# Top-k attention and the token stage behind it: half of the tokens enter the stage inside the attention's last steps

## The chip, the cores and the metric

The kernel runs on 8 cores of one Trainium2 chip at once. Each core has five engines with instruction streams of their own: TensorE (PE, matrix products; its weight loads are shown as PEld), VectorE (DVE), ScalarE (ACT), GpSimd (POOL) and SyncE (SP, which here only issues transfers). They are put in step by semaphores. The metric is the device time of the slowest core, in microseconds (us), as the median of several runs.

## The reference

The input is 2 batches of 1024 tokens with 256 channels, 154 context rows a batch, and a conditioning vector a batch that gives shifts, scales and gates. Four transformer layers follow each other, L0 to L3, in float32, with 16 heads of 16 channels. The part of interest is the end of L1:

```python
# L1, second half
h = _ln(x) * (1 + sc_mca) + sh_mca
q = h @ w_q + b_q;  k, v = split(ctx @ w_kv + b_kv)
scores = einsum('bqhd,bkhd->bhqk', q, k) / sqrt(16)     # 1024 x 154 a head
top_s, top_i = top_k(scores, 16)                        # the 16 largest of 154
o = softmax(top_s) @ v[top_i]
x = x + (o @ w_co + b_co) * g_mca
h = _ln(x) * (1 + sc_mlp) + sh_mlp
u = h @ w_m1 + b_m1                                     # 256 -> 2048
a, b = u[..., :1024], u[..., 1024:]
x = x + (silu(a) * b @ w_m2 + b_m2) * g_mlp             # 1024 -> 256
```

Then comes L2, a normalised cross attention whose queries are computed from this x.

## The kernel before, in words

Cores 0 to 3 work on one batch, 4 to 7 on the other; up to L2 every core of a batch computes all 1024 tokens, and in L3 it keeps 256 of them. The program is a chain of eight token stages (TOKEN_STAGES) with seven attentions between them (ATTENTION: self, cross, window, topk, cross, self, cross). A token stage holds what works token by token: the output projection of the attention before, the residual, a layer norm, an MLP where there is one, a second norm, and the queries for the attention that follows. The tokens of a stage go in two chunks of 512 (four tiles of 128 tokens each).

Every engine's program is written out by hand, in the order in which it runs. For the token stages this order comes from the class TokenOrder, which lists phases (proj, residual, spread, up, down, residual, spread, q) and lets chunk 1 follow one phase behind chunk 0; it also numbers every use of the four PSUM banks that take the results (`lin`, used in turn as `n % 4`), and the buffers. "spread" is the turn of the normalised rows, so that channels stand on partitions: transposes on TensorE (L694), a copy with scale and shift on ScalarE (L795). "up" is the first layer of the MLP, 16 tiles of 128 hidden channels by 512 tokens, each of two products over 128 channels (L754; in float32 the profile counts two matmul instructions for each, so four a tile). Tiles come in pairs: the first of a pair goes through Silu on ScalarE into gate_half (L827), the second through one VectorE operation that adds its bias and multiplies it with gate_half, into h. "proj" and "down" are products into 128 x 256 tiles (L730), which VectorE adds to x (L905) with statistics for the norm; GpSimd takes the inverse square root by a power (L654), VectorE normalises (L925). GpSimd also adds the second layer's bias to x ahead of time (L639 in pool_add_bias).

The top-k attention (pe_topk, act_topk, dve_topk and a loop in pool_attention) runs 8 halves p (4 units of 4 heads, by 2 chunks) of 8 steps k, so 64 steps n = 8p + k; halves 0 to 3 belong to chunk 0, 4 to 7 to chunk 1. A step covers two heads and 128 tokens: TensorE computes scores (L1608) two steps ahead; VectorE strikes the 16 largest scores of each row out (L1947 to L1961); ScalarE takes exponentials of all scores (L1776) and of those left after the strike (L1785); GpSimd subtracts the one from the other (L1285), so that the 16 weights remain; TensorE turns the weights (L1625 for the first 128 of the 154 columns, L1626 for the other 26); each second step ScalarE copies the turned weights (L1794) and their rest (L1802), and TensorE multiplies them with the values (L1638, L1641). The outputs of a half are turned once raw (L1560), divided by their sums on VectorE (L1841), turned back (L1568) and copied into o_t (L1694), some steps into the next halves.

Weights of later stages are loaded by SyncE's queue in halves p that WEIGHTS_DURING names, and the projection and second-layer weights are multiplied with their gates on GpSimd (pool_gating) in the steps before the last two of the loop.

## Time and profile before

| what | us |
|---|---|
| median of 3 runs | 1051.05 (1050.06 to 1052.72) |
| the profiled execution | 1050.84 |
| its span on the slowest core (core 1) | 1048.7 |
| the spans of its eight cores | 1039.1 to 1048.7 |
| TensorE busy | 881.5 (84%) |
| VectorE busy | 649.9 (62%) |
| ScalarE busy | 537.2 (51%) |
| GpSimd busy | 260.0 (25%) |

Busy shares are means over the whole span; the stages have different limits, so the views by stretch are what to read. In all views a time is counted from the span's start, and L followed by a number is a line of the kernel. The top-k attention runs from about 547 to about 704 us, and the token stage behind it (token stage 4) from there to about 850. The "granted clock" is TensorE's clock as a share of full speed: 1.00 stands for 2.4 GHz, 0.50 for 1.2 GHz, and a number between them is a mean over a stretch.

### The profile page before, as it was taken

What the parts mean: (1) busy time and instruction counts of PE and PEld (TensorE: products, weight loads), DVE (VectorE), ACT (ScalarE), POOL (GpSimd) and SP (SyncE); (2) the same over time, 40 slices, a digit from 0 to 9 for tenths busy, and PEclk for the clock granted to TensorE, in tenths of its full rate; (3) what the DMA queues carried; (4) which work ended last, traced back from release to release, by engine and by line L of the source; (5) the groups of instructions that cost most, each with busy time, mean ns of one, the idle gap of its engine ahead of it and who ended that gap; (6) DMA issues with size and microseconds to landing.
All of it is one profiled execution on the core that took longest, in us unless ns stands there. A gap on an engine that the chain in (4) does not pass through costs nothing.

```text
span 1048.7 us, 15803 instructions; the slowest of 8 cores (1039.1 to 1048.7 us)
## 1 busy us (share of the span) xinstructions
PE 881.5 (84%) x5152; PEld 437.9 (42%) x5152; DVE 649.9 (62%) x1916; ACT 537.2 (51%) x942; POOL 260.0 (25%) x324
## 2 busy tenths in 40 slices
PE   3889999999978889996777868789998798899577
PEld 1542222222242346655553434445646234434335
DVE  5998888888066641174569999955223765684231
ACT  1535666666833652153747878762122365347242
POOL 4513804500021421042025334633001121210021
PEclk9988999999996999995995666659999699889768
DMA  8456102000026300057122520000001410740110
GB/s 251 155 135 170 26 17 86 16 1 1 1 77 166 93 21 1 1 165 176 33 71 82 161 80 2 1 1 1 1 0 48 124 48 13 183 138 2 41 36 11
DMA packets 42232, 69.12 MB, mean 66 GB/s; under 512 B 10398, under 2 KB 30630, under 8 KB 41382
## 3 DMA queue, kind: packets, MB, share of 16 engines
q1 hardware_dynamic: 41530, 67.95, 23.2%
q8 instruction: 42, 0.69, 0.3%
q14 instruction: 40, 0.33, 0.1%
q10 hardware_dynamic: 620, 0.15, 0.1%
HBM read 51.54 MB, written 14.61 MB: 63 GB/s over the span
## 4 chain that ended last, share of the span: by engine, by line
PE 50%; DVE 25%; issue 10%; ACT 6%; DMA 4%; SPq 3%; POOL 2%; ACTq 0%; DVEq 0%; POOLq 0%
PE ps L754 9%; PE ps L730 8%; PE ps L1319 7%; PE ps L1393 6%; DVE work L1868 5%; DVE work L1871 3%; PE ps L1431 3%; PE ps L766 3%; PE ps L1354 3%; DVE work L1947 2%; DVE work L1953 2%; PE ps L1324 2%; SPq L1088 2%; PE ps L1402 1%; ACT work L1732 1%
## 5 line engine op out<-in xcount | busy, mean ns | idle before, releaser
L1732 ACT ACTIVATE work<-ps 128x1024 f32<-128x1024 f32 (+1 forms) x232 | 226.0, 984 | 159.4 <-PE ps L1354 56.3
L1868 DVE TENSOR_REDUCE work<-ps 128x1 f32<-128x512 f32 x320 | 206.0, 686 | 45.2 <-PE ps L1319 42.8
L1319 PE MATMUL ps<-work 96*128 96x512 bf16 x320 | 130.6, 416 | 15.8 <-DVE work L1868 8.2
L654 POOL TENSOR_TENSOR work<-work,minus_half 128x2 f32<-128x2 f32 (+1 forms) x36 | 27.1, 755 | 416.6 <-DVE work L879 416.6
L754 PE MATMUL ps<-work,weights 128*128 128x512 f32 (+1 forms) x224 | 91.8, 570 | 2.7 <-ACT work L795 2.7
L1871 DVE TENSOR_REDUCE work<-ps 128x2 f32<-128x308 f32 x144 | 62.5, 475 | 46.0 <-PE ps L1324 44.0
L1319 PEld LDWEIGHTS ps<-work 96*128 96x128 bf16 x320 | 31.0, 98 | 138.9 <-DVE work L1868 126.9
L905 DVE TENSOR_TENSOR x<-x,ps 128x512 f32<-128x512 f32 (+1 forms) x34 | 21.7, 638 | 94.9 <-PE ps L730 94.6
L1354 PE MATMUL ps<-work 98*128 98x512 bf16 x256 | 77.2, 385 | 1.0 <-ACT work L1732 0.7
L1841 DVE RECIPROCAL work<-ps 128x16 f32<-128x16 f32 (+1 forms) x48 | 11.7, 244 | 101.8 <-PE ps L1560 101.8
L766 PE MATMUL ps<-work,weights 128*128 128x512 f32 (+1 forms) x144 | 65.9, 609 | 9.6 <-ACT work L795 7.3
L1285 POOL TENSOR_TENSOR work<-work 128x308 f32<-128x308 f32 x64 | 53.5, 836 | 80.3 <-ACT work L1785 74.9
L1393 PE MATMUL ps<-work,v_ones 128*32 128x512 f32 x512 | 68.2, 604 | 0.4 <-ACT work L1732 0.4
L730 PE MATMUL ps<-weights,work 128*128 128x256 f32 x288 | 63.5, 381 | 2.5 <-ACTq L836 1.4
L645 POOL TENSOR_TENSOR work<-work 128x512 bf16<-128x512 f32 (+1 forms) x36 | 46.5, 1293 | 75.3 <-DVE work L867 75.3
L754 PEld LDWEIGHTS ps<-work,weights 128*128 128x128 f32 x224 | 43.3, 195 | 48.6 <-issue 46.7
L1324 PE MATMUL ps<-work 96*128 96x154 bf16 (+1 forms) x288 | 45.1, 270 | 19.1 <-DVE work L1871 5.6
L795 ACT ACTIVATE work<-ps,mod 128x512 f32<-128x512 f32 (+1 forms) x30 | 21.3, 763 | 76.0 <-PE ps L694 76.0
L730 PEld LDWEIGHTS ps<-weights,work 128*128 128x128 f32 x288 | 54.3, 190 | 12.2 <-ACTq L836 2.8
L1608 PE MATMUL ps<-work 96*128 96x154 bf16 x128 | 24.8, 292 | 36.0 <-ACT work L1776 35.7
L1776 ACT ACTIVATE work<-ps,work 128x154 f32<-128x154 f32 x128 | 42.7, 385 | 21.1 <-DVE work L1953 20.8
L1694 ACT ACTIVATE o_t<-ps,small 64x256 f32<-64x256 f32 (+1 forms) x96 | 43.3, 451 | 19.6 <-PE ps L1568 18.2
(142 smaller groups left out, 1567.3 us busy)
## 6 DMA issues: line engine op xcount, KB each, us to landing
q_parts<-work SPq DMA_DIRECT2D x20, 384.0 KB, 2.7
work<-q_parts SPq DMA_DIRECT2D x37, 192.0 KB, 3.4
work<-q_parts SPq DMA_DIRECT2D x37, 128.0 KB, 3.2
k_parts<-work SPq DMA_DIRECT2D x12, 384.0 KB, 2.9
work<-k_parts SPq DMA_DIRECT2D x24, 192.0 KB, 3.7
work<-k_parts SPq DMA_DIRECT2D x24, 128.0 KB, 3.4
work<-q_parts SPq DMA_DIRECT2D x37, 64.0 KB, 3.1
weights<-in_L_xcond_w_ada SPq DMA_DIRECT2D x1, 2304.0 KB, 11.5
```

Source lines behind the costliest of these rows:

```text
L645: nc.gpsimd.tensor_tensor(third, rest, second, ALU.subtract).then_inc(lo_ready, 1)
L730: last = nc.tensor.matmul(ps[:, n % 4, at * D:(at + 1) * D], src, w[:, k, :], start=(k == 0), stop=(k == ks - 1))
L754: last = nc.tensor.matmul(ps[:, n % 4, 0:W], w[:, k, mm * P:(mm + 1) * P], xt[it["xt"] % 2][:, k, 0:W], start=(k == 0), stop=(k == KT - 1))
L766: last = nc.tensor.matmul(ps[:, n % 4, 0:wq], w[:, k, col:col + P], xt[it["xt"] % 2][:, k, 0:wq], start=(k == 0), stop=(k == KT - 1))
L1285: nc.gpsimd.tensor_tensor(tk_prob(k % 2), tk_exp(k % 2), tk_rest[k % 2], ALU.subtract).then_inc(prob_ready, 1)
L1319: last = nc.tensor.matmul(dst, qs[0:R_PAIRS, j, t * P:(t + 1) * P], k_cols(a, u, R_PAIRS, j, kh * CW, CW), start=True, stop=True)
L1324: last = nc.tensor.matmul(dst[:, b * S:(b + 1) * S], qs[0:R_MAX, j, t * P:(t + 1) * P], k_cols(a, u, R_MAX, j, 0, S), start=True, stop=True)
L1354: last = nc.tensor.matmul(dst, k_cols(a, u, R_ALL, j, kt * P, P), qs[0:R_ALL, j, :], start=True, stop=True)
L1393: last = nc.tensor.matmul(out_bank[32 * j:32 * j + 32, :], v_ones[:, kt, u * HG + j, :], pr[:, j % 2 * CW:(j % 2 + 1) * CW], start=(kt == ...
L1732: nc.scalar.activation(dst, src, ACT.Exp, scale=SCALE).then_inc(exp_done, 1)
L1868: ins_ = nc.vector.tensor_reduce(rows_max[:, j, t, kh:kh + 1], src, AX.X, ALU.max)
L1871: ins_ = nc.vector.tensor_reduce(negs[:, jp * 2:jp * 2 + 2, t], src[:, 0:2 * S].rearrange("p (a s) -> p a s", a=2), AX.X, ALU.max, negate= ...
```

## The change

The engine programs of the token stages become generators. In token stage 4 those of chunk 0's first four phases (proj, residual, spread, up) yield the step of the top-k attention at which their next piece is due, and a new class, Beside, is asked once a step, in every engine's loop, for the pieces that are due (`beside.until(n)`). Chunk 0's heads are complete after half 3, its outputs some steps later.

- Steps 41 to 44: projection of chunk 0, one token tile a step (TensorE). Behind the strikes of steps 43 and 45: its two half residuals with statistics (VectorE). Steps 44 and 46: the powers (GpSimd). Behind step 46's strike: the norm. Step 47: transposes; step 48: the two copies (ScalarE).
- From step 48 on every second step one tile of the first layer, eight tiles in all (TensorE). ScalarE takes Silu of the first of each pair at steps 49, 53, 57, 61, and copies the second with its bias at 51, 55, 59, 63; GpSimd multiplies the two (steps 52, 56, 60, and behind the loop), and adds the second layer's bias to x at 48, 50, 52, 54. This split of the pair's second tile into a copy on ScalarE and a product on GpSimd replaces the VectorE operation for both chunks.
- Behind the attention: chunk 0's other eight tiles, chunk 1's projection, chunk 0's second layer, and only then chunk 1's spread and first layer. In these phases of chunk 0 PSUM banks 2 and 3 alone take the results (`order.banks`).
- Room is made for this. The turned weights of a step go into one bank of 384 columns (256 for two heads and 128 for their rests, which are turned by matmuls of 32 columns) and are copied by ScalarE in one operation a step. Buffers of the attention move into other tiles. Weights of token stage 4 are loaded in halves 0 and 1 of the attention (before: 1 to 3), the gating moves to steps 16 and on, and the raw outputs and normalisations come a step or two earlier.

```diff
+class Beside:
+    def __init__(self, pieces):
+        self.pieces = pieces
+        self.due = next(pieces)
+    def until(self, step):
+        while self.due is not None and self.due <= step:
+            self.one()
+    def one(self):
+        self.due = next(self.pieces, None)
+
+STEP_PROJ, STEP_SPREAD, STEP_UP, STEP_LATER = 41, 47, 48, 1000
...
+            sequence = [(t - c, c) for t in range(len(phases) + CH - 1) for c in range(CH) if 0 <= t - c < len(phases)]
+            if s == BESIDE_STAGE:
+                first = [(x, 0) for x in range(BESIDE_PHASES)]
+                sequence = first + [(0, 1), (1, 1), (BESIDE_PHASES, 0)] + [x for x in sequence if x not in first + [(0, 1), (1, 1), (BESIDE_PHASES, 0)]]
...
+                        if it["beside"]:
+                            self.banks.append(2 + len(self.banks) % 2)
...
-        WEIGHTS_DURING = [{1: (0, 4)}, {2: (0, 4), 3: (5, 8)}, {}, {4: (1, 4), 5: (4, 8)}, {6: (1, 8)}, {7: (1, 4)}, {}]
+        WEIGHTS_DURING = [{1: (0, 4)}, {2: (0, 4), 3: (5, 8)}, {}, {4: (0, 2), 5: (4, 8)}, {6: (1, 8)}, {7: (1, 4)}, {}]
...
+                    if it["spec"][3] == "swiglu":
...
+                        for m in range(FT):
+                            if it["beside"]:
+                                yield STEP_UP + 4 * m + 4
...
+                            nc.gpsimd.tensor_tensor(h[hn % 2][:, m, 0:it["w"]], gate_half[ab % 2][:, 0:it["w"]], xrest[ab % 2][:, 0:it["w"]], ALU.mult)\
+                                .then_inc(h_ready, 1)
...
+                            if it["beside"]:
+                                yield STEP_UP + 4 * m + 1
                             act.wait_ge(lin_full, n + 1)
...
+                            if it["beside"]:
+                                yield STEP_UP + 4 * m + 3
+                            n += 1
+                            act.wait_ge(lin_full, n + 1)
...
+                            nc.scalar.activation(xrest[ab % 2][:, 0:W], ps[:, bank_of(n), 0:W], ACT.Identity, bias=bias_col(bname, FT + m))\
+                                .then_inc(lin_free[bank_of(n)], 1)
...
-                        ins_ = nc.vector.scalar_tensor_tensor(out=h[hn % 2][:, m, 0:W], in0=ps[:, n % 4, 0:W], scalar=bias_col(bname, FT + m),
-                                                              in1=gate_half[ab % 2][:, 0:W], op0=ALU.add, op1=ALU.mult)
...
+            for n in range(8 * HV):
+                p, k = divmod(n, 8)
+                if n + 2 < 8 * HV:
+                    scores(n + 2)
+                if n:
+                    turn(n - 1)
+                if k == 5 and p:
+                    turn_raw(pe, s, p - 1, 0)
+                if k % 2 == 0 and n >= 4:
+                    pv(*divmod(n // 2 - 2, 4))
+                if k == 7 and p:
+                    turn_norm(pe, s, p - 1)
+                beside.until(n)
...
+            for n in range(8 * HV):
+                p, k = divmod(n, 8)
+                if n:
+                    rest_exponentials(n - 1)
+                all_exponentials(n)
+                if n >= 2:
+                    turned_copy(n - 2)
+                if k == 4 and p:
+                    raw(p - 1)
+                if k == 0 and p >= 2:
+                    final(p - 2)
+                beside.until(n)
...
                     strike(p, k)
-                    if k == 7 and p:
+                    if k == 6 and p:
                         normalise(p - 1)
+                    beside.until(p * 8 + k)
...
+                    pe_beside = Beside(pe_token(pe, BESIDE_STAGE, None))
+                    turn_last_raw, turn_last_norm = pe_topk(pe, s, pe_beside)
+                    turn_last_raw()
+                    pe_beside.one()
+                    turn_last_norm()
```

The rows below are the instruction streams as the programs list them, before and after. On ScalarE, before, a step of the loop late in the attention and the beginning of the next: L1785 are the exponentials of the scores left, L1776 those of all scores, L1794 and L1802 the copies of the turned weights.

```order
L1785 ACTIVATE work1<-work3,work1 128x154 [waits top_ready]
L1785 ACTIVATE work1<-work3,work1 128x154
L1776 ACTIVATE work3<-ps,work1 128x154 [waits max_done,prob_ready,neg_top_ready]
L1776 ACTIVATE work3<-ps,work1 128x154
L1794 ACTIVATE work2<-ps 128x512 [waits pv_done,turn_full]
L1802 ACTIVATE work2<-ps 26x512 [waits pv_done,turn_full]
L1785 ACTIVATE work1<-work3,work1 128x154 [waits top_ready]
L1785 ACTIVATE work1<-work3,work1 128x154
```

The copies of the turned weights stand between the exponentials of two steps. On ScalarE after the change, step 57 and the beginning of the next read so; L1861, L1853 and L1869 are what L1785, L1776 and L1794 with L1802 were, and L914 is Silu of the first layer's tile.

```order
L1861 ACTIVATE work0<-work3 128x154 [waits top_ready]
L1861 ACTIVATE work0<-work3 128x154
L1853 ACTIVATE work3<-ps,work3 128x154 [waits max_done,prob_ready,neg_top_ready]
L1853 ACTIVATE work3<-ps,work3 128x154
L1869 ACTIVATE work0<-ps 128x384 [waits pv_done,turn_full]
L914 ACT_TABLE_LOAD [waits h_ready]
L914 ACTIVATE work1<-ps,small 128x512 [waits lin_full]
L1861 ACT_TABLE_LOAD
L1861 ACTIVATE work0<-work3 128x154 [waits top_ready]
L1861 ACTIVATE work0<-work3 128x154
```

A load of Silu's table, Silu, and a load of the exponentials' table now stand between the copy of turned weights and the next exponentials; there are four such places in the attention.

On TensorE, before, behind the last strike: L1638 and L1641 multiply weights with values, L730 is the projection of chunk 0 and L1560 and L1568 turn the last outputs.

```order
L1638 MATMUL ps<-work2,v_ctx 32x128 [waits turned_rest,turned]
L1638 MATMUL ps<-work2,v_ctx 32x128 x3
L1641 MATMUL ps<-work2,v_ctx_rest 32x128 x4
L730 MATMUL ps<-weights0,o_t 128x256 [waits lin_free0,o_ready,lin_free1,weights_gated,w_loaded0]
L730 MATMUL ps<-weights0,o_t 128x256
L1560 MATMUL ps<-ident,work4 128x128 [waits o_ready,raw_ready]
L1560 MATMUL ps<-ident,work4 128x128 x3
L730 MATMUL ps<-weights0,o_t 128x256 x2
L1568 MATMUL ps<-ident,work6 128x128 [waits norm_ready]
L1568 MATMUL ps<-ident,work6 128x128
L730 MATMUL ps<-weights0,o_t 128x256 x4
L730 MATMUL ps<-weights0,o_t 128x256 [waits lin_free3,lin_free2,o_ready]
```

The projection of chunk 0 stands around the last turns of outputs, and chunk 1's follows it. After the change the same place reads so; L1723 and L1727 are values, L1648 and L1656 the turns of outputs, L834 the first layer's tiles 8 and 9 of chunk 0, and 10 to 15 follow in the same form before chunk 1's projection (L806).

```order
L1723 MATMUL ps<-work0,v_ctx 32x128 [waits turned]
L1723 MATMUL ps<-work0,v_ctx 32x128 x3
L1727 MATMUL ps<-work0,v_ctx_rest 32x128 x4
L1648 MATMUL ps<-ident,work4 128x128 [waits o_ready,raw_ready]
L1648 MATMUL ps<-ident,work4 128x128 x3
L834 MATMUL ps<-work8,weights0 128x512 [waits lin_free2]
L834 MATMUL ps<-work8,weights0 128x512
L1656 MATMUL ps<-ident,work6 128x128 [waits norm_ready]
L1656 MATMUL ps<-ident,work6 128x128
L834 MATMUL ps<-work8,weights0 128x512 [waits lin_free3]
L834 MATMUL ps<-work8,weights0 128x512
```

The projection of chunk 0 has moved ahead into steps 41 to 44, and first-layer tiles stand where it stood, each waiting for one of two banks.

On VectorE, before, around the end of a strike in the attention: L1955 to L1961 are the last four of its operations, L1841 and L1843 the normalisation of a half's outputs, and L1947 starts the next strike.

```order
L1955 MAX work1<-work3 128x8 [waits topk_link]
L1957 MAX work1<-work3 128x8 [waits max_done]
L1959 MATCH_REPLACE work3<-work1,work3 128x154 [waits topk_link]
L1961 MATCH_REPLACE work3<-work1,work3 128x154 [waits topk_link]
L1841 RECIPROCAL work6<-ps 128x16 [waits norm_t_full,raw_t_full]
L1843 TENSOR_TENSOR work6<-ps,work6 128x256 [waits rsum_ready]
L1947 MAX work1<-ps 128x8 [waits weight_ready,max_full]
L1948 MAX work1<-ps 128x8
```

After the change, at the end of step 43's or 45's strike (its last operations L2015 and L2017) stands a half residual (L990) with its statistics (L970, L973, L975), and then the next strike (L2003).

```order
L2015 MATCH_REPLACE work3<-work3 128x154 [waits topk_link]
L2017 MATCH_REPLACE work3<-work3 128x154 [waits topk_link]
L990 TENSOR_TENSOR x<-x,ps 128x512 [waits lin_full]
L970 BN_STATS work10<-x 128x6 [waits lin_free3]
L970 BN_STATS work10<-x 128x6
L973 BN_AGGR work10<-work10 128x2 [waits dve_link]
L973 BN_AGGR work10<-work10 128x2
L975 TENSOR_SCALAR work10<-work10 128x2 [waits dve_link]
L2003 MAX work3<-ps 128x8 [waits weight_ready,max_full]
```

The residual is added to the same stream, ahead of the next strike, and waits for the projection's result (lin_full).

## Rows read from the trace of the kernel before

**Rows 1.** Stretches of core 1: us, engines' busy times, clock, DMA share, GB/s

```profile
640.00:658.00 18.00, 13.62 (x122) 7.76 (x118) 17.68 (x103) 15.11 (x42) 9.84 (x13) 0.72 0.01 2
696.00:716.00 20.00, 16.49 (x101) 11.55 (x97) 8.72 (x30) 6.23 (x14) 2.56 (x4) 0.70 0.00 1
716.00:759.00 43.00, 42.88 (x138) 25.39 (x139) 11.66 (x25) 8.69 (x12) 7.54 (x11) 1.00 0.00 1
```

**Rows 2.** Timeline of VectorE: start us, us, operation, shapes, count, [idle before <-releaser]

```profile
547.96 0.33 DVE L1947 MAX8 work<-ps 128x8 f32<-128x154 f32 x1 [3.95 <-PE ps L1608]
...
640.01 0.25 DVE L1841 RECIPROCAL work<-ps 128x16 f32<-128x16 f32 x1
...
640.63 0.32 DVE L1947 MAX8 work<-ps 128x8 f32<-128x154 f32 x1
...
642.80 0.32 DVE L1947 MAX8 work<-ps 128x8 f32<-128x154 f32 x1
...
696.29 0.25 DVE L1841 RECIPROCAL work<-ps 128x16 f32<-128x16 f32 x1
```

**Rows 3.** The chain of waits, in token stage 4: start us, us, what

```profile
715.94 27.72 PE ps L754 x64
...
744.64 14.08 PE ps L730 x64
758.72 27.48 PE ps L754 x64
```

**Rows 4.** Timeline of ScalarE, two steps late in the attention

```profile
691.11 0.67 ACT L1776 ACTIVATE work<-ps,work 128x154 f32<-128x154 f32 x2 [0.67 <-DVE work L1953]
691.67 0.60 ACT L1794 ACTIVATE work<-ps 128x512 f32<-128x512 f32 x1
692.14 0.57 ACT L1802 ACTIVATE work<-ps 26x512 f32<-26x512 f32 x1
692.62 0.72 ACT L1785 ACTIVATE work<-work 128x154 f32<-128x154 f32 x2
693.28 0.67 ACT L1776 ACTIVATE work<-ps,work 128x154 f32<-128x154 f32 x2
```

**Rows 5.** Timeline of TensorE: the last turn of raw outputs

```profile
705.74 1.06 PE L1560 MATMUL ps<-ident,work 128*128 128x128 f32 x4
```

**Rows 6.** Timeline of ScalarE: the first Silu of token stage 4

```profile
716.48 1.28 ACT L827 ACT_TABLE_LOAD   x1
717.93 0.69 ACT L827 ACTIVATE work<-ps,small 128x512 f32<-128x512 f32 x1 [0.17 <-PE ps L754]
```

**Rows 7.** Timeline of TensorE: transposes of a norm, and what follows

```profile
801.09 1.04 PE L694 MATMUL ps<-ident,work 128*128 128x128 f32 x8
803.09 3.67 PE L766 MATMUL ps<-work,weights 128*128 128x512 f32 x8 [0.96 <-ACT work L795]
```

**Rows 8.** Timeline of GpSimd: a 128x512 operation, and the weights' difference

```profile
558.97 1.16 POOL L639 TENSOR_TENSOR work<-work 128x512 f32<-128x512 f32 x1
...
641.54 0.83 POOL L1285 TENSOR_TENSOR work<-work 128x308 f32<-128x308 f32 x1 [1.87 <-ACT work L1785]
```

**Rows 9.** Timeline of VectorE: two half residuals, and a norm

```profile
708.34 0.69 DVE L905 TENSOR_TENSOR x<-x,ps 128x512 f32<-128x512 f32 x1 [0.79 <-PE ps L730]
...
710.22 0.69 DVE L905 TENSOR_TENSOR x<-x,ps 128x512 f32<-128x512 f32 x1
...
712.10 0.73 DVE L925 TENSOR_SCALAR work<-x,work 128x256 f32<-128x256 f32 x2
```

**Rows 10.** A stretch of the attention in which weights are loaded

```profile
574.00:590.00 16.00, 12.48 (x113) 6.82 (x112) 15.82 (x94) 13.29 (x37) 5.51 (x7) 0.71 0.80 236
```

**Rows 11.** Timeline of TensorE: values, and turns of weights

```profile
690.87 0.66 PE L1638 MATMUL ps<-work,v_ctx 128*32 128x128 f32 x8
...
692.26 0.42 PE L1625 MATMUL ps<-ident,work 128*128 128x128 f32 x1
692.48 0.42 PE L1626 MATMUL ps<-ident,work 128*26 128x128 f32 x1
```

More of the change, by code:

```diff
@@ L273, in __init__ @@
                     items.append(it)
+                    while len(self.banks) < n["lin"]:
+                        if it["beside"]:
+                            self.banks.append(2 + len(self.banks) % 2)
+                        else:
+                            self.banks.append((self.banks[-1] + 1) % 4 if self.banks else 0)
             gates = branch_gates(s + 1) if 0 < s < len(TOKEN_STAGES) - 1 else []
             if gates:
-                items.append(dict(kind="gates", spec=("gates",), t0=0, nt=0, w=0, lin=n["lin"], gates=gates))
+                items.append(dict(kind="gates", spec=("gates",), t0=0, nt=0, w=0, lin=n["lin"], gates=gates, beside=False, later=False))
                 n["lin"] += len(gates)
+                for _ in gates:
+                    self.banks.append((self.banks[-1] + 1) % 4)
             self.stages.append(items)
@@ L691, in spread @@
                     pe.wait_ge(xt_ready, KT * n)
+                if it["beside"]:
+                    lin = order.stages[s][0]["lin"]
+                    for k in range(KT):
+                        pe.wait_ge(lin_free[bank_of(lin + k)], use_of(lin + k) + 1)
                 for k in range(KT):
                     for t in range(it["nt"]):
-                        last = nc.tensor.transpose(ps[:, PS_SPREAD + k, t * P:(t + 1) * P],
+                        last = nc.tensor.transpose(ps[:, spread_bank(it, k), t * P:(t + 1) * P],
                                                    xn[n % 2][:, t, k * P:(k + 1) * P], ident[:, :])
@@ L900, in dve_token @@
                     for half in range(2):
+                        if it["beside"]:
+                            yield STEP_PROJ + 2 + 2 * half
                         n = it["lin"] + half
@@ L1637, in pv @@
                 for j in range(HG):
[L1638 to L1639 removed]
+                    nc.tensor.matmul(ps[32 * j:32 * j + 32, PS_OUT, cols], v_ctx[:, layer, u * HG + j, :],
+                                     turned_pair(t % 2, j // 2)[:, j % 2 * P:(j % 2 + 1) * P], start=True, stop=False)
                 for j in range(HG):
[L1641 to L1642 removed]
+                    rows = slice(64 * (j // 2), 64 * (j // 2) + 64)
@@ L1643, in pv @@
+                    last = nc.tensor.matmul(ps[32 * j:32 * j + 32, PS_OUT, cols], v_ctx_rest[rows, layer, u, j, :],
+                                            turned_pair(t % 2, j // 2)[rows, 2 * P:3 * P], start=False, stop=True)
                 last.then_inc(pv_done, 1)
-            scores(0, 0)
-            scores(0, 1)
+            scores(0)
+            scores(1)
             token_banks_free(pe, s)
-            for p in range(HV):
-                for k in range(8):
-                    if k + 2 < 8:
-                        scores(p, k + 2)
-                    elif p + 1 < HV:
-                        scores(p + 1, k + 2 - 8)
-                    if k:
-                        turn(p, k - 1)
-                    elif p:
-                        turn(p - 1, 7)
-                    if k == 5 and p:
-                        turn_raw(pe, s, p - 1, 0)
-                    if k % 2 == 0 and k >= 4:
-                        pv(p, k // 2 - 2)
-                    elif k % 2 == 0 and p:
-                        pv(p - 1, k // 2 + 2)
-                    if k == 0 and p >= 2:
-                        turn_norm(pe, s, p - 2)
@@ L1668, in pe_topk @@
+            turn(8 * HV - 1)
             pv(HV - 1, 2)
```

369 lines of the change are left out of this document (180 added, 189 removed).

## The prediction, made before the changed kernel had run

> **What bounds the kernel now.** The busy time by stretch is read first [rows 1]. In the top-k attention VectorE is busy 17.68 of 18.00 us while TensorE runs at a mean clock of 0.72; between 696 and 716 no engine is full; from 716 to 759 TensorE is busy 42.88 of 43.00 us at full clock. So there are three regimes, and the change trades time among them. The timeline of VectorE then shows the loop: one strike (the eight operations that find sixteen scores) takes 642.80 - 640.63 = 2.17 us, and a normalisation of outputs ahead of it adds 640.63 - 640.01 = 0.62 [rows 2]; 64 strikes and 7 normalisations are 143.2 us, nearly all of the 148.3 us from the first one's start at 547.96 to the last one's end at 696.29, where the last normalisation follows. The chain of waits gives the marks of the token stage [rows 3]: its first layer starts at 715.94 and takes 27.7 us, the second 14.1, and chunk 1's first layer starts at 758.72. From the last strike to that mark it is 62.4 us, and about 20 of them are the tail of the attention, projection and norm, with TensorE waiting or at half clock.
>
> ScalarE is the engine to watch. Its operations back to back [rows 4]: the pair of exponentials over all scores 0.56 us (691.11 to 691.67), the copy of the turned weights 0.47, that of their rest 0.48, the pair over the left scores 0.66. A step has one of each pair and half of each copy, 1.70 us, so it has some 0.5 us free beside 2.17.
>
> **The change part by part.**
>
> Saved behind the attention. The first chunk's projection, norm, transposes and 8 of its 16 first-layer tiles no longer stand there, and the other 8 follow at once. From the last strike: the last turns, weighted values and copy of outputs lead to the turn of the raw outputs; the copy of the turned weights no longer stands behind the norm of the previous half, but ScalarE arrives late (below). I put the ninth tile's start at 8.5 us, against 9.4 for the same turn before (it began at 705.74 behind the first projection tile [rows 5]). A tile is four matmul instructions, 27.72 / 64 = 0.433 each [rows 3], so 1.73 us at full and 3.46 at half clock; I take 2.6 for this one, to 11.1. Then the last normalised outputs, their copy, a table load of 1.28 and a Silu of 0.69 [rows 6] before its bank is free: 3.9, to 15.0. Six more tiles 10.4, the second chunk's projection 3.5 (a quarter of the second layer's 14.08, as it has 2 of its 8 products a token tile), the second layer 14.08, and transposes with a wait for their copy that were hidden before, 803.09 - 801.09 = 2.0 [rows 7]. Sum 45.0: 62.4 - 45.0 = 17.4 saved. Chunk 1's hidden layer is now finished by a copy on ScalarE and a product on GpSimd (1.16 us for this shape [rows 8]) in place of one VectorE operation, about 1.1 us later ahead of its second layer. Net 16.3; with TensorE at full clock from the start it would be 18.5, with half clock all through 14.
>
> Added to VectorE. In steps 43 to 46 it gets two half residuals with statistics, 710.22 - 708.34 = 1.88 us each, and four norm operations, 2 x 0.73 [rows 9]: 5.2 us on the bound engine. The second half's norm also waits for GpSimd's power, which stands behind the weight product of step 46; that product waits for the exponentials after the same strike: 0.72 for them [rows 4], 0.83 for the product [rows 8], as I estimate another 0.83 for the power and 0.3 for the hand-overs, less the 1.46 that VectorE spends on the first half's norm: 1.2 us. Together 6.4; 5.2 if the power comes early, 8 if the norm is slowed by GpSimd beside it.
>
> Weights. The gating of weights goes from step 44 to step 18, at about 590 us. Its loads start at about 574 as before, now without pauses between; with queries and biases they are 4.2 MB by the shapes, and at the 236 GB/s that the stretch from 574 to 590 moved [rows 10] they land near 592. GpSimd's next product is late by some 2 us; the step ahead of it hides most. I take 0.5, bounds 0 and 4. Steps 0 to 40 are else unchanged: the turned rests now come as matmuls with 32 columns in the same bank, and the one copy of 384 columns replaces two halves (0.37 by 0.47 x 3/4, for 0.475).
>
> Added to ScalarE and TensorE in steps 48 to 63. Each four steps get one Silu, one copy with bias, and two table loads, as exponentials follow and precede. ScalarE: 4 x (0.66 + 0.56 + 0.37) = 6.4, loads 2.57, Silu 0.8, copy 0.6, and 0.7 as an estimate for a half's copies of outputs: 11.1 us. VectorE needs 4 x 2.17 + 0.31 = 9.0. So ScalarE becomes the bound, 2.1 us a group. Its copy also waits for TensorE: after the exponentials that a load held up come GpSimd's product (0.83 [rows 8], 1.03 with two hand-overs, an estimate), the turn, the weighted values and then the tile. Turns at half clock are 0.22 an operation (692.26 to 692.48), the values 0.65 a set of four, two sets [rows 11]: 1.03 + 0.86 + 1.3 + 3.46 = 6.7 us at half clock, 1.03 + 0.43 + 0.65 + 1.73 = 3.9 at full, where ScalarE arrives after 0.66 + 0.56 + 1.28 = 2.5. It waits 1.4 to 4.2 us, so a group takes 12.5 to 15.3 us, more if VectorE's next strike is held as well (16.5). TensorE stands idle during each load and Silu, and with such gaps its mean clock was 0.72 [rows 1]; but it is busier now. I take 12.8, near the full-clock end: 3.8 a group, and as the last group's end is counted in the tail above, three groups: 11.4. Ahead of them the spread's two copies, an output copy and the first Silu come in two steps running and put ScalarE 4.4 us back. Together 15.8; bounds 0 (all of it in ScalarE's free time) and 27.
>
> Sum, from 1050.84 of the profiled execution (span 1048.7): + 6.4 + 0.5 + 15.8 - 16.3 = + 6.4. I forecast 1057.0; the median of the runs shown, 1051.05, is 0.2 away and changes nothing.
>
> The table loads are where a rule of the Trainium skill speaks against the change. The load starts [rows 6] where the copy before it ended and the Silu follows 0.17 us behind it, a wait for TensorE: 1.28 us is all it costs there. The Trainium skill's page "ScalarE: Activation LUTs" (section "What ACT_TABLE_LOAD costs") gives the same 1283 ns for the load but adds about 1380 ns of drain for every switch to another set, 2.66 us in all. By that page the eight loads inside the attention would cost some 21 us instead of 10, an estimate from the page's figure. The trace of before shows no such drain.
>
> **The rivals.**
>
> Faster: ScalarE's additions vanish in its free time. The place is steps 48 to 63, where it has about 0.5 us a step, 2 a group, against 3.8 new. If waits overlap better than I think, the second bound vanishes, only VectorE's 6.9 is paid and 18.5 is saved: 1050.84 - 11.6 = 1039; with half of the excess left 1045. It decides from the point where a group takes under 10.3 us. For it: TensorE's queue and the two buffers let a late step be caught up. Against: 11.1 us of ScalarE's own time a group.
>
> No change: TensorE warm, so that ScalarE's copy waits little. Groups of 11.1 to 12, entry 4.4, saved 18.5: between - 1 and + 2, 1050 to 1053.
>
> Half clock throughout: groups of 16.5 and 14 saved: 6.9 + 4.4 + 22.4 - 14 = + 20, 1071. For it: in the loop the clock was at its lower level most of the time [rows 1]. Against: TensorE would then have no gap, and from 716 to 759, without one, it had full clock.
>
> A drain with each load: 1.4 us of idle ScalarE behind the loads of six switches on the path is + 8 on the forecast, 1065.
>
> **How the numbers follow.** Forecast of a slower kernel, 1054.5 to 1062: 0.45. Drain or half clock: 0.17. No change: 0.23. Faster: 0.15. A measurement can tell about 0.3%, 3.2 us. So faster 0.15, same 0.23, slower 0.62. The likeliest case has 1054 to 1062 for itself; for 8 in 10 the range goes down into the no-change case and part of the faster one, and up into the drain: 1046 to 1068.
>
> **What would show it.** Right: in the steps with Silu VectorE's first operation of a strike waits for ScalarE, VectorE's busy share there falls under 0.8, eight table loads stand in the attention, its last strike ends 20 to 24 us later than 696.3, and chunk 1's first layer starts 43 to 47 us behind it. Wrong: strikes that keep 2.2 to 2.4 us to the end (then the faster rival); a TensorE at half clock with groups of 16 us; more than 0.3 us between a load's end and the next activation with nothing else to wait for; a long wait of GpSimd near 590 us for weights.

## The result: 1.6% slower, above the stated range

The changed kernel takes 1.0161 times as long as the kernel before (95% interval 1.0121 to 1.0202). Its profiled execution took 1069.89 us (span 1068.1 on core 3) against 1050.84: 19 us more, where 6.2 were forecast, and beyond the 1068 at which the stated range ends. (Many runs had one die at a lower clock; the ratios, and the columns "rest" and "core" in the table of experiments, leave those out, so a plain median of all runs is not compared here.)

To see where the time went, each core's timeline was cut at four marks: the start of the first strike, the end of the last (its start and 2.17 us), and start and end of chunk 1's first layer. The loop is cut once more, by steps. Means over the eight cores, in us:

| stretch | before | after | difference | forecast |
|---|---|---|---|---|
| to the first strike | 542.4 | 545.5 | + 3.1 | 0 |
| loop, steps 0 to 40 | 94.8 | 96.3 | + 1.5 | + 0.5 |
| loop, steps 41 to 46 (projection, norm) | 13.6 | 24.3 | + 10.7 | + 6.4 |
| loop, steps 47 to 63 (Silu's tiles) | 39.9 | 60.6 | + 20.7 | + 15.8 |
| tail, to chunk 1's first layer | 62.1 | 43.9 | - 18.1 | - 17.4 |
| chunk 1's first layer | 27.6 | 27.7 | + 0.1 | 0 |
| from there to the end | 263.0 | 266.1 | + 3.1 | + 1.1 |
| sum | 1043.4 | 1064.5 | + 21.1 | + 6.4 |

The first row is mostly scatter, as far as can be seen: within one execution the cores start the loop up to 9 us apart (538.8 to 548.0 before), and kernels below whose program is that of the changed kernel up to there start it at means of 542.7 (e3) to 546.6 (e8). All of these lie above the 542.4 of the one trace before, so that a part of the row, some 2 us, may be the change's; no run separates it.

First, steps 41 to 46. VectorE's timeline on core 0 (start, us, operation, shapes, count, idle before it and its releaser), the two half residuals, to be read against [rows 9]:

```profile
648.92 0.69 DVE L990 TENSOR_TENSOR x<-x,ps 128x512 f32<-128x512 f32 x1 [2.05 <-PE ps L806]
650.95 0.33 DVE L2003 MAX8 work<-ps 128x8 f32<-128x154 f32 x1
...
657.24 0.69 DVE L990 TENSOR_TENSOR x<-x,ps 128x512 f32<-128x512 f32 x1 [1.86 <-PE ps L806]
659.27 0.33 DVE L2003 MAX8 work<-ps 128x8 f32<-128x154 f32 x1
```

Each residual with its statistics takes 2.03 us, and VectorE waits some 2 us for each: the second of its two token tiles of the projection is issued only in the step ahead, behind turns and values. TensorE (PE) on the same core, in the second case, and ScalarE's (ACT) wait ahead of it:

```profile
653.10 0.29 PE L1698 MATMUL ps<-work 96*128 96x154 bf16 x2 [2.46 <-ACT work L1853]
653.23 0.40 PE L1709 MATMUL ps<-ident,work 128*128 128x128 f32 x2
653.56 0.43 PE L1712 MATMUL ps<-ident,work 128*32 128x128 f32 x4
653.96 0.66 PE L1723 MATMUL ps<-work,v_ctx 128*32 128x128 f32 x8
654.55 0.65 PE L1727 MATMUL ps<-work,v_ctx_rest 64*32 64x128 f32 x8
655.13 2.07 PE L806 MATMUL ps<-weights,o_t 128*128 128x256 f32 x4
```

```profile
652.28 0.67 ACT L1853 ACTIVATE work<-ps,work 128x154 f32<-128x154 f32 x2 [3.87 <-DVE work L2009]
```

TensorE sat idle for 2.46 us until ScalarE's exponentials came, and these had waited 3.87 us for the strike that the first residual had put back. The tile then took 2.07 us; the same four matmuls took 2.07 at 644.04 and 1.13 at 647.75 and 649.51, so that the late start is the residual's doing and the slow tile may not be. One residual makes the next one's product late.

Second, Silu's steps. ScalarE on core 3, one group of four steps from load to load, to be read against [rows 4, 6]:

```profile
692.29 1.28 ACT L914 ACT_TABLE_LOAD   x1
693.59 0.69 ACT L914 ACTIVATE work<-ps,small 128x512 f32<-128x512 f32 x1
694.29 1.28 ACT L1861 ACT_TABLE_LOAD   x1
695.59 0.74 ACT L1861 ACTIVATE work<-work 128x154 f32<-128x154 f32 x2
...
698.48 0.49 ACT L1869 ACTIVATE work<-ps 128x384 f32<-128x384 f32 x1
702.19 0.69 ACT L922 ACTIVATE work<-ps,small 128x512 f32<-128x512 f32 x1 [3.22 <-PE ps L834]
702.78 0.72 ACT L1861 ACTIVATE work<-work 128x154 f32<-128x154 f32 x2
...
707.27 1.28 ACT L914 ACT_TABLE_LOAD   x1
```

707.27 - 692.29 = 15.0 us, of which 3.22 are a wait for the tile; ScalarE's own work is 11.56 (the last row of the stretches below), put at 11.1. Silu starts 0.02 us behind its load's end (693.57), the exponentials 0.02 behind theirs: there is no drain. TensorE, and what it was granted (columns as in [rows 1]):

```profile
697.02 0.29 PE L1698 MATMUL ps<-work 96*128 96x154 bf16 x2 [2.19 <-ACT work L1853]
699.10 3.05 PE L834 MATMUL ps<-work,weights 128*128 128x512 f32 x4
```

```profile
694.00:697.00 3.00, 0.84 (x8) 0.43 (x5) 1.41 (x7) 2.97 (x7) 0.53 (x1) 1.00 0.00 0
697.00:699.00 2.00, 1.98 (x24) 0.97 (x24) 2.00 (x14) 1.93 (x6) 1.23 (x3) 0.72 0.00 0
699.00:701.00 2.00, 2.00 (x7) 0.87 (x4) 2.00 (x8) 0.00 (x0) 1.71 (x2) 0.50 0.00 0
692.29:707.27 14.98, 11.81 (x81) 5.62 (x81) 11.28 (x56) 11.56 (x26) 5.86 (x8) 0.89 0.01 2
```

While ScalarE loads tables, TensorE has 0.84 us of work in 3; behind that its granted clock falls to 0.50, and the tile takes 3.05 us where four instructions at full clock take 1.73 [rows 3]. VectorE (DVE) then waits for ScalarE's late exponentials, three strikes out of four:

```profile
696.58 0.33 DVE L2003 MAX8 work<-ps 128x8 f32<-128x154 f32 x1 [0.99 <-ACT work L1861]
703.76 0.33 DVE L2003 MAX8 work<-ps 128x8 f32<-128x154 f32 x1 [1.69 <-ACT work L1861]
706.43 0.33 DVE L2003 MAX8 work<-ps 128x8 f32<-128x154 f32 x1 [0.41 <-ACT work L1861]
```

One cost more stands in these steps, for which the prediction has no term. A strike's operation on 128x2 takes 0.16 us, but 1.21 where GpSimd multiplies a tile's halves beside it, and it ends when that product does (core 3):

```profile
699.53 1.21 DVE L2008 TENSOR_SCALAR work<-work 128x2 f32<-128x2 f32 x1
699.45 1.27 POOL L726 TENSOR_TENSOR work<-work 128x512 f32<-128x512 f32 x1
```

In steps 47 to 63 this held the strikes up by 3.7 us on each core, by 0.8 before. How much of it is on the path is not shown, as VectorE waits for ScalarE in many of these steps as well.

Third, the end of chunk 1's first layer in the chain of waits (start, us, what):

```profile
773.02 27.72 PE ps L834 x64
...
800.77 0.70 ACT work L922
801.47 0.07 issue
801.53 1.27 POOL work L726
802.80 0.04 issue
802.85 15.77 PE ps L806 x64
```

The copy and the product leave TensorE idle for 802.85 - 800.74 = 2.1 us, 1.1 more than before, and the second layer takes 15.77 in place of 14.08. By stretch (core 3):

```profile
803.00:804.00 1.00, 1.00 (x5) 0.84 (x6) 0.44 (x2) 0.00 (x0) 1.00 (x2) 0.84 0.08 16
804.00:805.00 1.00, 1.00 (x4) 0.82 (x3) 0.94 (x3) 0.00 (x0) 0.11 (x1) 0.50 0.00 0
806.00:807.00 1.00, 1.00 (x4) 0.76 (x3) 0.00 (x0) 0.00 (x0) 0.00 (x0) 0.50 0.00 0
807.00:808.00 1.00, 1.00 (x6) 0.90 (x5) 0.00 (x0) 0.00 (x0) 0.00 (x0) 0.95 0.00 0
```

The clock is at 0.50 for some 3.4 us, at about 4 matmuls a us instead of 6: that is the 1.7 us. All eight cores show it (15.75 to 15.77).

### The profile page after: what moved, and what is told of

Its sections match the earlier page's. It is cut to its first block, busy times and chain, and to the rows that moved or that the text cites. A ratio compares the mean times of both kernels' runs of the same rounds, so it can differ in the third digit from the quotient of the medians.

```text
span 1068.1 us, 16087 instructions; the slowest of 8 cores (1059.8 to 1068.1 us)
## 1 busy us (share of the span) xinstructions
PE 884.5 (83%) x5292; PEld 434.9 (41%) x5292; DVE 642.2 (60%) x1900; ACT 552.9 (52%) x969; POOL 276.5 (26%) x341
## 4 chain that ended last, share of the span: by engine, by line
PE 49%; DVE 22%; issue 9%; ACT 8%; DMA 5%; SPq 4%; POOL 2%; ACTq 0%; DVEq 0%; POOLq 0%
PE ps L834 9%; PE ps L806 8%; PE ps L1407 7%; PE ps L1481 6%; DVE work L1924 6%; PE ps L1519 3%; DVE work L1927 3%; PE ps L1442 3%; PE ps L846 2%; SPq L1175 2%; PE ps L1412 2%; PE ps L1490 1%; PE ps L1648 1%; ACT work L1810 1%; SPq L1141 1%
## 5 line engine op out<-in xcount | busy, mean ns | idle before, releaser
L1924 DVE TENSOR_REDUCE work<-ps 128x1 f32<-128x512 f32 x320 | 205.8, 686 | 46.9 <-PE ps L1407 44.8
L834 PE MATMUL ps<-work,weights 128*128 128x512 f32 (+1 forms) x224 | 101.7, 611 | 4.0 <-ACT work L876 2.7
L990 DVE TENSOR_TENSOR x<-x,ps 128x512 f32<-128x512 f32 (+1 forms) x34 | 21.7, 638 | 111.4 <-PE ps L806 111.0
L1374 POOL TENSOR_TENSOR work<-work 128x308 f32<-128x308 f32 x64 | 50.1, 784 | 105.7 <-ACT work L1861 90.1
L846 PE MATMUL ps<-work,weights 128*128 128x512 f32 (+1 forms) x144 | 65.7, 607 | 9.6 <-ACT work L876 7.3
L806 PE MATMUL ps<-weights,work 128*128 128x256 f32 x288 | 65.1, 388 | 3.5 <-POOL work L726 2.1
L834 PEld LDWEIGHTS ps<-work,weights 128*128 128x128 f32 x224 | 45.4, 208 | 51.0 <-issue 46.3
L806 PEld LDWEIGHTS ps<-weights,work 128*128 128x128 f32 x288 | 55.6, 194 | 13.5 <-POOL work L726 2.9
L1853 ACT ACTIVATE work<-ps,work 128x154 f32<-128x154 f32 x128 | 42.9, 387 | 34.6 <-DVE work L2009 34.3
L1774 ACT ACTIVATE o_t<-ps,small 64x256 f32<-64x256 f32 (+1 forms) x96 | 43.3, 451 | 15.8 <-PE ps L1656 14.4
```

The lines of the kernel that those rows point to most:

```text
L806: last = nc.tensor.matmul(ps[:, bank_of(n), at * D:(at + 1) * D], src, w[:, k, :], start=(k == 0), stop=(k == ks - 1))
L834: last = nc.tensor.matmul(ps[:, bank_of(n), 0:W], w[:, k, mm * P:(mm + 1) * P], xt[it["xt"] % 2][:, k, 0:W], start=(k == 0), stop=(k == KT ...
L846: last = nc.tensor.matmul(ps[:, bank_of(n), 0:wq], w[:, k, col:col + P], xt[it["xt"] % 2][:, k, 0:wq], start=(k == 0), stop=(k == KT - 1))
L1374: nc.gpsimd.tensor_tensor(tk_prob(n % 2)[:, :, 0:S], tk_exp(n % 2), tk_rest(n % 2), ALU.subtract).then_inc(prob_ready, 1)
L1924: ins_ = nc.vector.tensor_reduce(rows_max[:, j, t, kh:kh + 1], src, AX.X, ALU.max)
```

## The experiments

All are edits of the changed kernel. Means over eight cores in us; "rest" is from the end of chunk 1's first layer to the end (263.0 before); "core" is the median, over the dies of all runs, of a die's median core (before: 1045.0 to 1045.9 in the three sessions). For e4_none it rests on four cores, for e3, e5, e6 and e7 on 8 to 12. Scatter of the start of the loop and of the rest is some us between cores, so single edits are read from their own stretch, and the times only where a ratio with its interval is given.

| run | 0-40 | 41-46 | 47-63 | loop | tail | rest | core |
|---|---|---|---|---|---|---|---|
| after | 96.3 | 24.3 | 60.6 | 181.3 | 43.9 | 266.1 | 1064.9 |
| e4_none | 96.6 | 14.3 | 39.6 | 150.5 | 68.5 | 265.3 | 1058.1 |
| e1_no_up | 96.9 | 24.3 | 41.4 | 162.7 | 55.4 | 265.3 | 1054.4 |
| e2_no_table | 96.4 | 24.6 | 48.1 | 169.1 | 42.6 | 264.5 | 1049.0 |
| e3_proj_pairs | 96.6 | 21.4 | 60.6 | 178.5 | 44.0 | 266.0 | 1059.3 |
| e5_copies_later | 96.7 | 24.3 | 54.4 | 175.3 | 43.1 | 265.8 | 1056.8 |
| e6_vector_chunk1 | 96.3 | 24.6 | 60.7 | 181.6 | 44.0 | 262.4 | 1061.1 |
| e7_silu_pairs | 96.3 | 24.3 | 55.0 | 175.5 | 41.9 | 265.6 | 1056.9 |
| e8_silu_all | 97.3 | 21.4 | 53.5 | 172.1 | 41.2 | 262.9 | 1051.0 |
| e10_tanh_all | 96.7 | 21.6 | 44.8 | 163.1 | 41.7 | 264.7 | 1041.2 |
| e11_tanh_gating | 95.6 | 21.8 | 45.0 | 162.3 | 41.9 | 264.1 | 1040.0 |

**Nothing beside the attention.**

```diff
-STEP_PROJ, STEP_SPREAD, STEP_UP, STEP_LATER = 41, 47, 48, 1000
+STEP_PROJ, STEP_SPREAD, STEP_UP, STEP_LATER = 1000, 1000, 1000, 1000
```

> The changed kernel with nothing beside the attention: all pieces of token stage 4 come behind the loop, in the new order of its phases; the rewritten loop (one copy of 384 columns a step, rests turned by matmuls of 32 columns, earlier loads and gating of weights) stays. Theory A (the rewritten loop costs next to nothing by itself): the loop takes 149 to 151 us (148.3 before), the first strike begins as late as in the changed kernel (545.5 against 542.4) if that start belongs to the change, and at 541 to 544 if it is scatter. Rival E (the rewritten loop is a good part of the 33 us): the loop takes 156 us or more. The tail grows to 62 to 70 us, since chunk 1's work no longer fills chunk 0's waits; time 1053 to 1065 us.

The loop takes 150.5: the rewritten loop costs 2.2 us, 1.7 of them in steps 0 to 40, and not a good part of the 33. The first strike begins at 543.8 on the cores that "rest" counts, inside the range given for scatter.

This run also says what the rearrangement costs before any work is moved: the new order of phases makes the tail 68.5 us, 6.4 more than before, and the rest is 2.3 longer, so that by these marks and its median core the kernel is already 11 to 13 us behind the kernel before (by the runs' ratio 1.0115, 0.9957 to 1.0273, which alone would not settle it). Measured from here, the work beside the attention adds 30.8 us to the loop and takes 24.6 off the tail.

**Projection and norm beside, no tiles.** The four due steps of the first layer (TensorE's, ScalarE's two, GpSimd's product) become STEP_LATER.

> The changed kernel, but no first-layer tile, Silu or copy with bias inside the attention: projection, residual, norm and transposes of chunk 0 stay in steps 41 to 48, all 16 tiles follow behind the loop. Marks, as means over the eight cores: the loop (first strike's start to last strike's end) took 148.3 us before and 181.3 after; the tail (to chunk 1's first layer) 62.1 and 43.9. Theory A (my account of the two traces: steps 41 to 46 cost 10.7 us, the steps from 47 on 20.7, and these come from Silu's tiles): the loop falls to 161 to 164, since steps 49 to 63 go back to about 2.2 us each, and the tail grows by eight tiles of 1.73 us to 57 to 59. Rival B (the strikes are slow because TensorE's and ScalarE's rewritten loop runs late once it has been thrown out of step at 43 to 46): steps 49 to 63 stay above 3 us on average and the loop above 170.

Theory A holds: steps 47 to 63 are back at 41.4, so the loop isn't slow because it was thrown out of step. The tail grew by 11.5 only, to 55.4 where 57 to 59 were expected: 2.4 less than eight tiles of 1.73. It is still 1.0118 (1.0031 to 1.0204) of before: projection and norm alone cost more in the loop (10.7) than the tail gives back (62.1 - 55.4 = 6.7).

**No table loads.**

```diff
-                            nc.scalar.activation(gate_half[ab % 2][:, 0:W], ps[:, bank_of(n), 0:W], ACT.Silu, bias=bias_col(bname, m))\
+                            nc.scalar.activation(gate_half[ab % 2][:, 0:W], ps[:, bank_of(n), 0:W], ACT.Identity if it["beside"] and m < 4 else ACT.Silu, bias=bias_col(bname, m))\
```

> The changed kernel with Identity in place of Silu in the four activations that fall inside the attention (so that part of the MLP's first layer is computed without Silu), which takes the eight table loads out of the loop and leaves every other instruction. After, a group of four steps with one Silu takes 15.2 us, of which the two loads are 2.57 us of ScalarE. Theory A (the loads stand on the path, and with them the pauses of TensorE): a group falls to 10.5 to 12.6 us and the loop from 181.3 to 167 to 173. Rival C (what a group waits for is TensorE's tile, of which ScalarE's copy with bias waits 3.2 us; the loads stand beside that): groups stay at 14 to 15 us, the loop at 177 or more. A drain behind a load of 1.4 us, were there one, would make it 2 x 1.4 more a group than the loads' own 2.57, below 10.

This kernel leaves Silu out for four tiles and so does not compute the reference; it serves for its times alone. Steps 47 to 63 lose 12.5 us, 2.3 more than the eight loads' 10.3. A group takes 11.2 us on core 3, inside theory A's range. No difference to the time of before can be told by the runs (0.9992, 0.9892 to 1.0093); the median core is some 4 us above it. ScalarE waits for tiles still, but less (core 3):

```profile
681.11 0.69 ACT L922 ACTIVATE work<-ps,small 128x512 f32<-128x512 f32 x1 [1.44 <-PE ps L834]
...
686.72 0.69 ACT L914 ACTIVATE work<-ps,small 128x512 f32<-128x512 f32 x1 [1.31 <-PE ps L834]
```

and TensorE, now without long pauses, is at full clock on this core, which it was not even in the loop before [rows 1]:

```profile
674.00:690.00 16.00, 12.53 (x108) 6.13 (x110) 13.76 (x76) 12.46 (x37) 7.02 (x10) 1.00 0.01 2
```

From strike 49 to strike 62 the eight cores' mean granted clocks were 0.56 to 0.64 before, 0.81 to 0.83 in the changed kernel, and 0.93 to 0.98 here. So the loads cost their own time and some 2 us more, with a lower clock behind them; rival C fell.

**Projection a step earlier.**

```diff
-                            yield STEP_PROJ + t
+                            yield STEP_PROJ + 2 * (t // 2)
```

> The changed kernel with the projection's four token tiles two a step, at steps 41 and 43 instead of one a step at 41 to 44, so that each half residual finds its product a step earlier. After, VectorE waits 1.8 to 2.1 us for the projection ahead of each of the two residuals (on core 0: 2.05 and 1.86). Theory A (these waits are on the path): steps 41 to 46 fall from 24.3 us to 20 to 21.5, the loop from 181.3 to 177 to 178.5, the time by about 3.5 us. Rival D (TensorE is the bound there, and two tiles in one step delay its scores and turns instead): steps 41 to 46 stay above 23 us.

Steps 41 to 46 lose 3.0 us, inside theory A's range. VectorE's waits for the projection were on the path.

**ScalarE's copies a step later.** Due steps of Silu, copy and product: 4m + 2, + 4, + 5 in place of + 1, + 3, + 4.

> The changed kernel with Silu and the copy with bias each one step later (50 + 4m and 52 + 4m in place of 49 and 51; GpSimd's product too), so that TensorE has two steps for a tile. After, ScalarE waits 3.2 us for the tile ahead of the copy and a group of four steps takes 15.2 us. Theory A (this wait is on the path beside the loads): a group falls to 11.5 to 13 us, the loop from 181.3 to 172 to 176. Rival F (the loads alone set the group; TensorE's pauses come with them and the wait moves elsewhere): the loop stays at 178 or more.

The loop falls by 6.0 us, to 175.3, inside theory A's range, though the groups take 13.1 to 13.6 us on average, a little above the 11.5 to 13 expected. The wait was on the path; steps 47 to 63 still take 54.4, with the eight loads in place.

**Two Silus a load.** The tiles' order becomes a, a, b, b (`mm = m // 4 * 2 + m % 2 + m % 4 // 2 * FT`), with the due steps to match.

> The changed kernel with chunk 0's tiles in the order a, a, b, b (two of Silu's, then two of the others), so that two Silus follow one table load and the attention has four loads instead of eight; each operation still comes one step behind its tile. Theory A (loads are on the path with their 1.28 us each and some more through TensorE's pauses: taking all eight away took 13 us off steps 47 to 63): the loop falls by 5 to 8 us, to 173 to 176. Rival H (what costs is each time that ScalarE is late, and two Silus between two loads make it 4 us late at once, which VectorE's two buffers don't cover): the loop stays at 178 to 182.

5.7 us off the loop with half of the loads: theory A.

**Chunk 1 finished by VectorE.** L922's copy and GpSimd's product are left to chunk 0; for chunk 1 VectorE's scalar_tensor_tensor of the kernel before comes back.

> The changed kernel, but chunk 1's hidden layer is finished by VectorE's one operation for bias and product, as before the change, and not by a copy on ScalarE and a product on GpSimd. After, the last tile's copy and product leave TensorE idle for 2.1 us (0.97 before), its granted clock then falls to 0.50 for some 3.5 us, and the second layer takes 15.8 us in place of 14.1. Theory A (the lower clock follows from that pause): the pause goes back to about 1.0 us, the second layer to 14.1, and the time from the end of chunk 1's first layer to the end from 266.3 to 262.5 to 263.5 us. Rival G (the second layer is slow for another reason, as the order of phases or GpSimd's work beside it): it stays at 15.8 and only 1.1 us is won.

```profile
784.98 7.31 PE ps L834 x17
...
792.31 0.76 DVE work L994
...
793.26 14.08 PE ps L806 x64
```

In this chain (core 0) the pause is 793.26 - 792.29 = 0.97 again and the second layer 14.08, on all eight cores; the rest falls by 3.7 us (262.4). So the lower clock does not come without the longer pause. But the pause alone does not bring it: e7_silu_pairs keeps the copy and the product, has the same pause of 2.1 us, and its second layer takes 14.08 on all eight cores (core 0):

```profile
764.24 27.72 PE ps L837 x64
...
792.74 1.27 POOL work L727
...
794.06 14.08 PE ps L807 x64
```

With that pause the second layer was slow on every core in the changed kernel, e3 and e5, on five cores in e4, three in e1, two in e2 and none in e7. What decides between them is not shown.

**All of these, with Silu.**

> The changed kernel with Silu kept, but its tiles in the order a, a, b, b (four table loads instead of eight), the copies with bias two steps behind their tiles, the projection two tiles a step, and chunk 1 finished by VectorE. Alone, the pairs took 6 us off steps 47 to 63 (60.9 to 54.8), later copies 6 (54.7), the projection 3.4 off steps 41 to 46, VectorE's finish some 3 off the rest. Theory A (they add, but for the part of the waits that pairs and later copies share): steps 47 to 63 50 to 52 us, the loop 168 to 171, the tail 42, the rest 262 to 264, the median core 1045 to 1049. Rival (each late step costs the same wherever it comes from): steps 47 to 63 stay at 54 to 55, the median core at 1050 or more.

Between the two theories: 53.5 us is 1.5 less than pairs alone, and the median core, 1051.0, lies on the rival's side. The gains of pairs and later copies are mostly the same one. By the runs' ratio it takes 1.0079 (1.0024 to 1.0133) of before.

**Silu without its table.** In the pairs inside the attention:

```diff
+                            nc.scalar.activation(half_gate[ab % 2][:, 0:W], ps[:, bank_of(n), 0:W], ACT.Identity, bias=half_bias[:, m:m + 1],
+                                                 scale=0.5).then_inc(lin_free[bank_of(n)], 1)
...
+                            nc.scalar.activation(gate_half[ab % 2][:, 0:W], half_gate[ab % 2][:, 0:W], ACT.Tanh)
...
+                                nc.gpsimd.tensor_tensor(second, second, half, ALU.mult).then_inc(h_half, 1)
+                                nc.gpsimd.tensor_tensor(tanh, tanh, second, ALU.mult).then_inc(h_half, 1)
+                                nc.gpsimd.tensor_tensor(h[hn % 2][:, m, 0:it["w"]], tanh, second, ALU.add).then_inc(h_ready, 1)
```

> The changed kernel with four things altered: in the four pairs inside the attention Silu(a) is made as (a/2)(1 + tanh(a/2)), a copy and a Tanh on ScalarE and three products or sums on GpSimd (no table load is then left in the attention, as the program lists none there); each of ScalarE's operations on a tile comes one step later than before; the projection goes two tiles a step at 41 and 43; and chunk 1's hidden layer is finished by VectorE's one operation as in the kernel before. Means of undisturbed cores so far: loop 148.3 before, 181.3 after (steps 0 to 40 96.3, 41 to 46 24.5, 47 to 63 60.8), 169 with Identity in Silu's place; tail 62.1, 43.9 and 42; from the end of chunk 1's first layer to the end 262.5, 266.3 and 265. Theory A (the terms are separate: loads and waits for tiles 47 to 63, waits for the projection 41 to 46, the late last product and the lower clock behind it in the rest): steps 47 to 63 fall to 42 to 46, 41 to 46 to 21.2, the loop to 160 to 164, the tail is 41 to 43, the rest 262 to 263.5, the time 1041 to 1049, below the kernel before. Rival C (ScalarE or GpSimd is full in these steps, with three activations a pair and 3.8 us of GpSimd): steps 47 to 63 stay above 50, the time at 1052 or above.

Steps 47 to 63 take 44.8 us, 4.9 more than before for a norm's copies and eight tiles; theory A, but for the rest (264.7, where 262 to 263.5 were expected). That is 8.7 us less than e8, which has the other three edits too, but four loads and another order of tiles. The Trainium skill's page "ScalarE: Activation LUTs" (section "Table sets: the hidden batching unit") puts exp and tanh into one set; the trace agrees, as no load stands between them. By the runs' ratio this can't be told from before (0.9986, 0.9934 to 1.0038); its median core is 4 us below.

**And the gating of weights later.** `TOPK_GATING` 24 in place of 16.

> The kernel of the run with tanh and the three other edits, with the gating of weights on GpSimd moved from steps 16 on to steps 24 on, so that it waits for no load. On undisturbed dies so far the median core took 1045.0 to 1045.7 us before, 1064.9 after and 1041.2 with tanh. Theory A (steps 0 to 40 are 1.6 us longer than before, 1.1 of them in steps 18 to 23, where GpSimd waits for the weights' load ahead of its product): steps 0 to 40 fall from 96.5 to 95.2 to 95.8 us, the median core to 1039.5 to 1041.5. Rival (the extra time is GpSimd's gating operations themselves, wherever they stand, and the loop's new form): steps 0 to 40 stay at 96.2 to 97, the median core at 1040.5 to 1042.5.

Steps 0 to 40 lose 1.1 us, and GpSimd no longer waits for loads there as it did in the changed kernel (core 3):

```profile
588.95 0.73 POOL L1300 TENSOR_TENSOR branch_bias<-branch_bias,branch_gate 128x256 f32<-128x256 f32 x1 [1.41 <-DMA branch_bias<-in_branch_bias]
...
593.64 0.73 POOL L1305 TENSOR_TENSOR weights<-weights,branch_gate 128x256 f32<-128x256 f32 x1 [1.29 <-DMA weights<-in_L_xcond_Wq]
```

This version is ahead of both kernels: 0.9888 (0.9821 to 0.9954) of before by the runs' ratio, 1040.0 against 1045.9 by the median core, which at 0.6% is the smaller gain and the one that the marks bear out. On core 1, ScalarE and the stretch around it:

```profile
669.96 0.70 ACT L929 ACTIVATE work<-ps,half_bias 128x512 f32<-128x512 f32 x1
...
672.12 0.64 ACT L933 ACTIVATE work<-work 128x512 f32<-128x512 f32 x1
...
674.82 0.69 ACT L937 ACTIVATE work<-ps,small 128x512 f32<-128x512 f32 x1
```

```profile
669.00:684.00 15.00, 13.08 (x112) 6.48 (x112) 14.62 (x82) 13.40 (x37) 10.24 (x13) 1.00 0.01 2
```

Three activations a pair and none of them waits; VectorE is busy 14.62 of 15 us, and TensorE at full clock (0.95 to 0.99 from strike 49 to 62 on the eight cores).

## Why the prediction was wrong

The direction and the mechanism were right: VectorE waits for ScalarE in the steps with Silu, eight loads stand in the attention. Four terms were too small; a fifth, the entry, was too large, and the saving was about right.

- "I take 12.8, near the full-clock end." This failed most. Groups of 12.5 to 15.3 us were worked out, and they took 15.0 to 15.4 on core 3 (loads at 677.12, 692.29, 707.27, 722.62): the upper end. ScalarE's wait for the tile was 3.2 to 4.2 us, not the 1.7 that 12.8 holds. The three groups cost 7.1 us more than forecast; the entry, put at 4.4, came out some 2 us cheaper, by difference. "But it is busier now" came true on average, as the granted clock in these steps rose to 0.81 to 0.83, and was the wrong ground all the same: the tile that ScalarE waits for runs behind the pause that each pair of loads makes, and there the clock was 0.50.
- Added to VectorE, 6.4: the work was sized well in sum (2.03 for a residual put at 1.88; the norm with its wait 2.55, put at 2.66), the norm's part by luck, as its first pair of operations took 1.31 us instead of 0.73, and its wait 0.59 instead of 1.2 (core 0). But nothing stood for VectorE's wait for the projection, 2.05 and 1.86. The prediction asked what a moved product delays, not whether it is there in time; e3 took 3.0 of this away.
- Chunk 1's finish, 1.1 us later: exactly that, but the lower clock that followed the longer pause here cost 1.7 more; e6, with the pause as before, had neither.
- Weights, 0.5: steps 0 to 40 took 1.5 more; later gating takes 1.1 off.
- Saved behind the attention, 17.4: 18.1. The first layer of chunk 1 starts 43.9 us behind the last strike, inside the 43 to 47 given. The last strike ends 32.8 us later than 696.3 (core 3), not 20 to 24.

Of the rivals, half clock throughout (1071) came nearest to the time, but by luck: its groups of 16.5 us were too long, the granted clock in these steps was 0.81 to 0.83, and in the tail, where it had the lower clock, TensorE was granted 0.96 to 1.00 from 729 to 773 us. The drain is refuted by the 0.02 us behind each load, though the Trainium skill's page "ScalarE: Activation LUTs" (section "What ACT_TABLE_LOAD costs") has about 1380 ns there; the measurement decides, and the page's 1283 ns for the load itself agree. The faster rival's 1039 to 1045 came into reach only with the loads gone, the projection, the copies and the gating moved, and chunk 1 finished by VectorE (e11, whose profiled execution took 1044.15).

## What to carry to other kernels

As these runs have it, work put beside a loop that is bound elsewhere is free only as long as each piece's input was ready a step earlier and each engine's step still fits: count the waits that the new piece itself makes, not only its busy time. Between exponentials, build another function from one of the same table (here Silu from Tanh) before paying two loads each time. Where a price depends on the clock, look at the pause that the change itself puts ahead of that work, take the rows behind such a pause, and give the price at either level, as the same pause was not always followed by the lower one. And price the rearrangement with nothing moved (e4) before the gain is counted.

## What the runs showed of the hardware

An idle stretch of 2.1 us, at the end of a layer at full clock, was followed by some 3.4 us at 0.50 (core 3) and a layer of 15.8 us on all eight cores of the changed kernel, and by a layer of 14.08 on all eight of e7; with about 1.0 us of idling at the same place the layer behind it took 14.08 us, as at full clock, on every core of the five kernels that have it so (before, e6, e8, e10, e11). From strike 49 to 62 the granted clock was 0.56 to 0.64 with VectorE full and TensorE in short work (before), 0.62 to 0.75 in the rewritten loop with nothing added (e4), and 0.93 to 0.99 with eight tiles added and no loads (e2, e10, e11): with more work for TensorE its other work ran faster.

VectorE's small operation in the strike (0.16 us) lasted until GpSimd's operation beside it ended, to within 0.03 us, in each of the 91 cases over 0.3 us on the changed kernel's eight cores.
